# Six full expert tiles of the first five groups are placed beside the last group's norms, routing and scatter

## The chip, the cores and the metric

The kernel runs on one core of a Trainium2 chip. The metric is the device time of one execution in microseconds (us). The engines are TensorE (PE in the rows, its weight loads PEld), VectorE (DVE), ScalarE (ACT) and GpSimd (POOL); SyncE (SP) only issues transfers. Each engine works its own queue strictly in order and waits on semaphores; the queues are written out by the program.

## The reference

The input is `x` of 4 sequences x 1024 tokens x 256 features, all float32. Three things are computed on it.

- A decoder layer: a linear-time "flow" attention with 16 heads (sigmoid queries and keys, running sums over the tokens, causal within a sequence), a residual layer norm, a feed-forward of width 1024 with gelu, and a second residual layer norm. The result is added to `x` and normed a third time: `x = layernorm(x + attn_ref(x))`.
- A mixture of 8 experts: `logits = x @ router_w.T`, each token goes to the one expert with the largest logit, `h = square(relu(x @ expert_fc[e]))`, `out = h @ expert_proj[e].T`, with 1024 hidden units.
- A last residual layer norm: `layernorm(x + out)`.

The expert of a token is known only when its first three norms are done, so tokens must be sorted by expert in between.

## The kernel before, in words

**Groups and lags.** The 4096 tokens are worked in G = 8 groups of 512 (four chunks of 128 each). A group passes five stages, each one period behind the other (`LAG`): `a` projections and first sums, `p` masked scores and mixing, `b` the feed-forward, `c` second and third norm, new rows and logits, `d` choice of expert, counting and scatter. For each engine a list (`PE_ORDER`, `DVE_ORDER`, `ACT_ORDER`, `POOL_ORDER`, lines 70 to 100) gives the order of the steps in a period, and `all_groups` (line 104) writes out 12 periods: n = 0 to 11, a step of stage s working on group n - LAG[s]. In period 9 only the feed-forward of group 7, stage c of group 6 and stage d of group 5 are left; in period 10 stage c of group 7; in period 11 stage d of group 7.

**Sorting.** `routed_rows` in HBM has room for 32 tiles of 128 rows for each expert and one spare tile. Before group g is scattered into it, SP overwrites the tiles that the group might touch with an empty row (`empty_tiles`, line 318, eight transfers; its pair of semaphores `gone` makes it wait for the scatter of group g - 2). Stage d counts the tokens of each expert (`count`, line 603, on TensorE), VectorE gives each token its place (`place_rows`, line 1188), and POOL scatters four chunks with indirect transfers (`scatter`, line 909).

**Tile table.** When group 7 is counted, VectorE works out in 13 dependent steps (lines 1216 to 1232) how many tiles each expert has and, for 39 tile slots (32 + 7, enough for any routing), which expert and which tile of rows each one is. Semaphore `rt` counts these steps; `R_EXPERT` = 8 and `R_DONE` = 13 are the marks that SP and TensorE wait for.

**Expert tiles.** A tile j has slot s = j % 3. SP loads its rows (`load_rows`, line 356, after tile j - 3 is added up) and its expert's up weights, 1 MB (`load_up`, line 349, after the up products of tile j - 3). The projections of all eight experts, 1 MB each, stay in SBUF; SP loads them behind its last `empty_tiles` (line 341). TensorE transposes the rows (`turn_rows`, L626), makes the up products in two halves (`up`, L641), and one tile later the down products (`down`, L650). ScalarE copies the transposed rows and makes the relu (`take_rows`, `hidden`), VectorE squares (`square`, L1239), adds the rows and norms (`finish`, L1249 to L1260) with a power taken by POOL, and POOL stores the rows at their tokens' places (`store`, L937). The loop takes three tiles a turn. Before the first tile TensorE waits for `R_EXPERT` and for all projections, SP for `R_DONE`, the spare tile and all scatters.

**Memory.** The tiles of part 1 (`s1`) and part 2 (`s2`, the experts' tiles) lie over one another in SBUF; a block `beside_ffn` of 3072 elements keeps the projections off tiles that are still read. The down products use bank `pb`, which is the feed-forward's bank too.

Of the kernel before, what the change touches and what calls it, by code (L numbers as in the profile page):

```python
# [8 lines left out]
I32 = mybir.dt.int32  # L9
# [23 lines left out]
BESIDE_FFN = 3072  # L33


class Event:
# [42 lines left out]

DVE_ORDER = [  # L80
# [4 lines left out]
    ("p_mix", 3), ("a_comp", 0), ("c_choose", 0), ("b_add", 0),  # L85
]
# [8 lines left out]

POOL_ORDER = [
# [3 lines left out]
]  # L100
LAG = {"a": 0, "p": 1, "b": 2, "c": 3, "d": 4}


def all_groups(order, steps):

    for n in range(G + max(LAG.values())):
        for name, i in order:
            g = n - LAG[name[0]]
            if 0 <= g < G:
                steps[name](g, g % 2, i)  # L110


def build(nc, x_d, xT_d, wqkvo_d, bq_d, bk_d, bv_d, bo_d, g1_d, be1_d, w1_d, b1_d, w2_d, b2_d, g2_d, be2_d,
          g1c_d, be1c_d, rw_d, fc_d, pj_d, out_d):
    ctx = ExitStack()
    with ctx:
# [21 lines left out]
        tile_at, tile_at_i = sb("tile_at", [P, SLOTS]), sb("tile_at_i", [P, SLOTS], I32)  # L138

        part1 = ExitStack()

        def s1(name, shape, dt=F32):
            return sb(name, shape, dt, part1)
# [19 lines left out]
        empty = s1("empty", [P, ROW])  # L165
        wqkvo = s1("wqkvo", [P, 4, KT, D])
# [34 lines left out]
        count_up = s1("count_up", [P, L])  # L201
# [12 lines left out]
        actT = s2("actT", [P, 3, FE, P])  # L214
# [3 lines left out]
        count_i, filled = s2("count_i", [P, E], I32), s2("filled", [P, E])  # L218
        end, unused = s2("end", [P, E]), s2("unused", [P, E])
        passed, expert_f = s2("passed", [P, SLOTS, E]), s2("expert_f", [P, SLOTS])  # L220
        skipped, over = s2("skipped", [P, SLOTS, E]), s2("over", [P, SLOTS])
        expert, at_tile = s2("expert", [P, SLOTS], I32), s2("at_tile", [P, SLOTS], I32)
        fc = s2("fc", [P, 3, KT, HD])
        s2("beside_ffn", [P, BESIDE_FFN])
        pj = s2("pj", [P, E, FE, D])
        part2.close()

# [25 lines left out]
        scattered, gone = [sem("scattered0"), sem("scattered1")], [sem("gone0"), sem("gone1")]  # L253
# [28 lines left out]
        def _(sp):  # L282
# [35 lines left out]
            def empty_tiles(g, half):  # L318
                wait_scattered(sp, g, half)
                for e in range(E):  # L320
                    at = e * NT + g * NC
                    sp.dma_start(tiles_d[:, at:at + NC, :], empty[:].unsqueeze(1).broadcast_to([P, NC, ROW])).then_inc(gone[half], 16)
# [4 lines left out]
            for g in range(2):  # L327
                empty_tiles(g, g)
            load_xT(2, 0)
            for g in range(2, G + 2):  # L330
                if g + 1 < G:
                    load_xT(g + 1, (g + 1) % 2)
                if g < G:
                    load_x(g)
                if g >= 4:
                    empty_tiles(g - 2, g % 2)
# [3 lines left out]

            ev["h1b"].wait(sp, G - 1, NC)
            for e in range(E):
                load_expert(e)
# [5 lines left out]
            def load_up(t, s, e):  # L349
                if not isinstance(t, int):  # L350
                    M["up"].wait(sp, t * 3 + s - 3, 2)
                    apart(sp)
# [3 lines left out]
            def load_rows(t, s, n):  # L356
                if not isinstance(t, int):
# [8 lines left out]
            first_at = [of_tile(at_tile, s, E * NT) for s in range(3)]  # L366
# [3 lines left out]
            for s in range(3):  # L370
                load_rows(0, s, first_at[s])
            with sp.Fori(1, SLOTS // 3) as t:
# [8 lines left out]
        def _(pe):  # L381
# [204 lines left out]
            def route(g, half, c):  # L586

                ev["xr"].wait(pe, g, c + 1)
                ev["xatc"].wait_if_any(pe, g + 2, c + 1)
                ev["xrtc"].wait(pe, g, c)  # L590
# [12 lines left out]
            def count(g, half, _):  # L603
# [5 lines left out]
                for d in range(1, NC + 1):  # L609
# [5 lines left out]
            all_groups(PE_ORDER, {"a_proj": project, "a_dots1": dots1, "a_share1": share1, "a_dots2": dots2,  # L615
                            "a_comp": comp_carry, "p_share2": share2, "p_pairs": pairs, "p_mix": mix,
                            "b_turn": turn, "b_up": up_ffn, "b_down": down_ffn, "c_route": route, "c_logit": logit, "d_count": count})

            h_bank, x_bank, o_bank = (ps0, ps1), pa, pb

            def turn_rows(t, s):
                j = t * 3 + s
                pe.wait_ge(xs_in[s], t * 16 + 16)
# [21 lines left out]
            def down(t, s, own):  # L645
# [3 lines left out]
                for f in range(FE):  # L649
                    last = nc.tensor.matmul(o_bank[:, 0:D], actT[:, s, f, :], pj[:, bass.ds(own, 1), f, :].rearrange("p a n -> p (a n)"),  # L650
                                            start=(f == 0), stop=(f == FE - 1))
                last.then_inc(M["down"].sem, 1)

            pe.wait_ge(rt, R_EXPERT)
            for e in range(E):
                pe.wait_ge(experts_in[e], 16)
            turn_rows(0, 0)

            def three_tiles(t, first, last):
                before = None if first else expert_of(t * 3 - 1)  # L660
                for s in range(3):
# [6 lines left out]
                    elif not first:  # L668
# [4 lines left out]
            three_tiles(0, True, False)  # L673
            with pe.Fori(1, SLOTS // 3 - 1) as t:
                three_tiles(t, False, False)
            down(SLOTS // 3 - 1, 2, three_tiles(SLOTS // 3 - 1, False, True))

        @block.scalar
        def _(act):
# [76 lines left out]
            def turned_row(g, half, c):  # L756
# [5 lines left out]
            all_groups(ACT_ORDER, {"a_proj": squash, "a_dots2": exps,  # L762
                             "p_share2": split_q, "p_pairs": take_k, "p_mix": take_x, "b_turn": take_h, "b_up": gelu,
                             "c_row": take_row, "c_route": turned_row, "p_norm": norm1})

# [553 lines left out]
```

## Time and profile before

| what | value |
|---|---|
| median of 3 runs | 950.68 us (950.64 to 950.81) |
| profiled execution: own time, span | 950.89 us, 949.1 us |
| mean granted clock of TensorE | 0.943 of full speed |
| TensorE matmuls busy | 842.2 us, 89% |
| weight loads busy | 638.4 us, 67% |
| VectorE busy | 573.5 us, 60% |
| POOL busy | 311.6 us, 33% |
| ScalarE busy | 254.6 us, 27% |
| moved by transfers | 110.49 MB, mean 116 GB/s |

The span runs from the first to the last instruction; the profiled execution's own time is 1.8 us longer. All times in the rows are us from the span's start. A busy share is a mean over stages with different limits, so it does not say what bounds a given stretch: for that the slices and windows show where TensorE is idle, the chain of waits shows what ended last at each point, and the timelines give durations and, in square brackets, the idle time ahead of an instruction and what ended it.

### The profile page before, as it was taken

Reading aid. Unit: us, or ns where it says so; the run is one execution under the profiler, and the core shown is the slowest. Engines: PE = TensorE matmul, PEld = TensorE weight load, DVE = VectorE, ACT = ScalarE, POOL = GpSimd, SP = SyncE. Lnnn points to the kernel's source line nnn. Section 1 sums busy time; section 2 is a strip of 40 time slices with the busy share of each in tenths; the row PEclk is TensorE's granted clock in tenths of the full one; section 3 lists DMA queues with packets and bytes.
Section 4 is the critical chain, followed back from the end, with each engine's and each line's share of the span. In section 5 each row is a group of like instructions: output and inputs, shape, how many; then the busy total and the mean of one; then the engine's idle time right before and its main releaser. Section 6 shows DMA issues by size and latency. Waiting matters only on the chain.

```text
span 949.1 us, 18771 instructions
## 1 busy us (share of the span) xinstructions
PE 842.2 (89%) x6694; PEld 638.4 (67%) x6695; DVE 573.5 (60%) x1313; ACT 254.6 (27%) x460; POOL 311.6 (33%) x425
## 2 busy tenths in 40 slices
PE   6585799999999999999999999735999999999995
PEld 3343556566666666666566666525999999999994
DVE  6867567788877877887887745331344344434442
ACT  1120332522623524424424222211122112211220
POOL 8110411613523614515416436340222222222222
PEclk9577799999999999999999999856999999999998
DMA  8930000000001601602502405794455555555550
GB/s 260 319 114 1 1 23 2 1 1 26 21 2 29 219 2 44 205 2 65 162 1 96 131 9 195 231 389 176 159 177 169 194 180 168 175 201 166 169 171 1
DMA packets 69679, 110.49 MB, mean 116 GB/s; under 512 B 5229, under 2 KB 54255, under 8 KB 69616
## 3 DMA queue, kind: packets, MB, share of 16 engines
q1 hardware_dynamic: 66208, 101.17, 32.9%
q0 software_dynamic: 3408, 8.46, 2.4%
q8 instruction: 42, 0.69, 0.3%
q14 instruction: 21, 0.17, 0.1%
HBM read 66.94 MB, written 43.58 MB: 116 GB/s over the span
## 4 chain that ended last, share of the span: by engine, by line
PE 84%; DVE 6%; ACT 3%; issue 2%; DMA 2%; POOL 2%; POOLq 0%; DVEq 0%; SPq 0%; ACTq 0%
PE bank L641 15%; PE bank L650 14%; PE bank L571 12%; PE bank L580 11%; PE bank L398 6%; PE bank L533 4%; PE bank L548 4%; PE bank L501 3%; PE bank L404 3%; PE bank L422 2%; PE bank L525 2%; ACT xat L727 1%; PE bank L510 1%; PE bank L560 1%; PE bank L414 1%
## 5 line engine op out<-in xcount | busy, mean ns | idle before, releaser
L874 POOL TENSOR_TENSOR rstd<-vare,minus_half 128x1 f32<-128x1 f32 x96 | 66.4, 694 | 325.6 <-DVE vare L1122 324.8
L641 PEld LDWEIGHTS bank<-xsT,fc 128*128 128x128 f32 x1248 | 147.7, 195 | 3.8 <-issue 1.9
L641 PE MATMUL bank<-xsT,fc 128*128 128x128 f32 x1248 | 148.2, 278 | 1.4 <-issue 0.8
L650 PE MATMUL bank<-pj,actT 128*128 x624 | 141.3, 380 | 0.9 <-DVE res L1250 0.9
L650 PEld LDWEIGHTS bank<-pj,actT 128*128 128x128 f32 x624 | 115.5, 190 | 15.4 <-issue 1.3
L580 PE MATMUL bank<-w2s,hT 128*128 128x256 f32 x512 | 122.9, 383 | 0.4 <-ACT hT L746 0.4
L571 PE MATMUL bank<-n1T,w1s 128*128 128x512 f32 x256 | 122.2, 600 | 0.7 <-ACT n1T L741 0.7
L580 PEld LDWEIGHTS bank<-w2s,hT 128*128 128x128 f32 x512 | 93.3, 190 | 21.1 <-issue 5.9
L776 ACT ACTIVATE relu<-bank 128x512 f32<-128x512 f32 x78 | 46.6, 597 | 223.0 <-PE bank L641 204.1
L1112 DVE TENSOR_TENSOR sm<-bank,upto 128x512 f32<-128x512 f32 x128 | 79.4, 683 | 32.5 <-PE bank L501 32.5
L1239 DVE TENSOR_TENSOR actT<-bank,relu 128x512 f32<-128x512 f32 x78 | 53.8, 689 | 58.2 <-ACT relu L776 56.2
L934 POOL TENSOR_TENSOR mrstd<-mvare,minus_half 128x1 f32<-128x1 f32 x39 | 22.1, 566 | 193.2 <-DVE mvare L1257 193.2
L571 PEld LDWEIGHTS bank<-n1T,w1s 128*128 128x128 f32 x256 | 46.3, 191 | 39.2 <-issue 32.1
L398 PE MATMUL bank<-xT,wqkvo 128*128 128x512 f32 x128 | 62.1, 636 | 6.7 <-DMA xT<-in_xT 5.8
L1249 DVE COPY token<-xs 128x1 int32<-128x1 int32 x39 | 6.0, 154 | 97.7 <-PE bank L650 97.7
L746 ACT ACTIVATE hT<-bank,b1s 128x512 f32<-128x512 f32 x64 | 43.7, 683 | 75.2 <-PE bank L571 75.2
L937 POOL DMA_INDIRECT out_rows<-y,token x39 | 40.4, 1036 | 52.2 <-DVE y L1260 52.2
L398 PEld LDWEIGHTS bank<-xT,wqkvo 128*128 128x128 f32 x128 | 25.6, 204 | 38.6 <-issue 38.6
L533 PE MATMUL bank<-sm,vpad 128*32 128x128 f32 x1024 | 44.6, 285 | 5.3 <-DVE sm L1112 5.3
L548 PE MATMUL bank<-wqkvo,xat 128*128 128x256 f32 x128 | 37.0, 412 | 12.1 <-ACT xat L727 12.1
L501 PE MATMUL bank<-qm,kT 32*128 32x256 f32 x512 | 37.6, 408 | 9.4 <-DVE num L1041 5.3
L533 PEld LDWEIGHTS bank<-sm,vpad 128*32 128x32 f32 x1024 | 33.2, 112 | 15.9 <-issue 13.6
(179 smaller groups left out, 1207.9 us busy)
## 6 DMA issues: line engine op xcount, KB each, us to landing
fc<-in_fc SPq DMA_DIRECT2D x39, 1024.0 KB, 5.0
routed_rows<-empty SPq DMA_DIRECT2D x64, 520.0 KB, 6.7
pj<-in_pj SPq DMA_DIRECT2D x8, 1024.0 KB, 11.5
xs<-routed_rows SPq DMA_DIRECT2D x39, 130.0 KB, 2.0
xT<-in_xT SPq DMA_DIRECT2D x8, 512.0 KB, 6.8
x<-in_x SPq DMA_DIRECT2D x8, 512.0 KB, 4.0
wqkvo<-in_wqkvo SPq DMA_DIRECT2D x4, 256.0 KB, 4.1
w1s<-in_w SPq DMA_DIRECT2D x1, 1024.0 KB, 7.6
```

The costliest lines, as they stand in the source:

```text
L398: last = nc.tensor.matmul(BANK4[n][:], w[:, k, chunk(m)], xT[:, half, k, :], start=(k == 0), stop=(k == KT - 1))
L501: last = nc.tensor.matmul(BANK4[i][:, m * 2 * P:(m + 1) * 2 * P], kT[rows, half, m, chunk(c)], qm[rows, :, m, chunk(c)], start=True, stop= ...
L533: last = nc.tensor.matmul(pm[32 * j:32 * j + 32, chunk(m)], vpad[:, half, c, 4 * m + j, 32 * e:32 * e + 32], sm[:, j, 2 * m + e, :], start ...
L548: last = nc.tensor.matmul(pa[:, 0:D], xat[:, c % 2, m, :], wo[:, m, :], start=(m == 0), stop=(m == KT - 1))
L571: last = nc.tensor.matmul(pb[:], w1[:, k, chunk(f)], n1T[:, k, :], start=(k == 0), stop=(k == KT - 1))
L580: last = nc.tensor.matmul((po0, po1)[c // 2][:, (c % 2) * D:(c % 2) * D + D], hT[:, f % 2, chunk(c)], w2[:, f, :], start=(f == 0 and c % 2 ...
L641: last = nc.tensor.matmul(h_bank[n][:, chunk(f)], fc[:, s, k, chunk(4 * n + f)], xsT[:, k, :], start=(k == 0), stop=(k == KT - 1))
L650: last = nc.tensor.matmul(o_bank[:, 0:D], actT[:, s, f, :], pj[:, bass.ds(own, 1), f, :].rearrange("p a n -> p (a n)"), start=(f == 0), st ...
L776: nc.scalar.activation(relu[:, n], src[:], ACT.Relu).then_inc(M["relu"].sem, 1)
L874: nc.gpsimd.tensor_tensor(rstd[:, n, c], vare[:, n, c], minus_half[:], ALU.pow)\
L1112: nc.vector.tensor_tensor(sm[:, n], BANK4[n][:].rearrange("p (h t) -> p h t", h=4), upto[:].unsqueeze(1).broadcast_to([P, 4, P]), ALU.mult)\
L1239: nc.vector.tensor_tensor(actT[:, s, 4 * n:4 * n + 4, :].rearrange("p f t -> p (f t)"), src[:], relu[:, n], ALU.mult).then_inc(M["act"].se ...
```

## The change

**Order.** `all_groups` writes out periods 0 to 8 from the lists as before (`LAST_PERIODS` = 9). What is left, stages b to d of the last groups, follows from four new lists, one for each engine, in which steps of six expert tiles (`m_turn`, `m_up`, `m_down` on TensorE, `m_rows`, `m_hidden` on ScalarE, `m_square`, `m_finish` on VectorE, `m_store` on POOL) stand between them. On TensorE the first early tile stands behind the last down products of the feed-forward (`("b_down", 7, 7)`); ahead of it three pieces of group 6's routing are missing that were there before: its logits of chunks 2 and 3 and its transposition of chunk 3.

**Table in two parts.** When group 4 is counted (period 8), VectorE works out the full tiles of groups 0 to 4 for each expert (`early_tiles`: 13 steps, then 8 more that note what is taken) and the first six of them are tiles 0 to 5. When group 7 is counted, `late_tiles` (13 steps) gives the other 33 slots.

**Loads.** SP empties the tiles of group g in its turn g, without waiting for a scatter (each group has its own semaphore `gone[g]`). Behind the last attention norm, the five-group table and the scatters of groups 0 to 4 it loads rows and up weights of tiles 0 to 2, then all eight projections, then tiles 3 to 5, and waits for the late table and all scatters only ahead of tile 6.

**Memory.** Part 2 lies over the attention's tiles alone; feed-forward, second and third norm keep theirs. The third slot of the squared hidden units is the feed-forward's `hT`, down products go to bank `pc`, and `beside_ffn` is gone.

```diff
+EARLY, EARLY_GROUP = 6, 4
+LATE = SLOTS - EARLY
+LAST_PERIODS = G + 1
+PE_LAST = [
+    ("b_turn", 7, 0), ("b_up", 7, 0), ("d_count", 5, 0), ("b_up", 7, 1), ("b_down", 7, 0), ("c_route", 6, 0),
...
+    ("b_up", 7, 6), ("b_up", 7, 7), ("c_route", 6, 2), ("b_down", 7, 6), ("b_down", 7, 7), ("m_turn", 0, 0),
+    ("m_up", 0, 0), ("c_logit", 6, 2), ("m_turn", 1, 0), ("c_route", 6, 3), ("c_logit", 6, 3), ("m_up", 1, 0),
+    ("m_down", 0, 0), ("m_turn", 2, 0), ("d_count", 6, 0), ("m_up", 2, 0), ("c_route", 7, 0), ("m_down", 1, 0),
+    ("c_logit", 7, 0), ("c_route", 7, 1), ("c_logit", 7, 1), ("c_route", 7, 2), ("m_turn", 3, 0), ("c_logit", 7, 2),
+    ("m_up", 3, 0), ("c_route", 7, 3), ("c_logit", 7, 3), ("m_down", 2, 0), ("d_count", 7, 0), ("m_turn", 4, 0),
+    ("m_up", 4, 0), ("m_turn", 5, 0), ("m_down", 3, 0), ("m_up", 5, 0), ("m_down", 4, 0),
+]
+DVE_LAST = [
...
+    ("m_square", 0, 0), ("c_sum3", 7, 0), ("c_sum3", 7, 1), ("c_choose", 6, 0), ("c_sum2", 7, 2), ("m_square", 1, 0),
+    ("m_finish", 0, 0), ("c_sum2", 7, 3), ("d_count", 6, 0), ("c_sum3", 7, 2), ("c_sum3", 7, 3), ("m_square", 2, 0),
+    ("m_finish", 1, 0), ("m_square", 3, 0), ("c_choose", 7, 0), ("m_finish", 2, 0), ("d_count", 7, 0),
+    ("d_tiles", 7, 0), ("m_square", 4, 0), ("m_finish", 3, 0), ("m_square", 5, 0), ("m_finish", 4, 0),
+]
+POOL_LAST = [
...
+    ("c_sum3", 7, 0), ("c_sum2", 7, 2), ("c_sum3", 7, 1), ("m_store", 0, 0), ("c_sum2", 7, 3), ("c_sum3", 7, 2),
+    ("c_sum3", 7, 3), ("m_store", 1, 0), ("d_count", 6, 0), ("m_store", 2, 0), ("d_count", 7, 0), ("m_store", 3, 0),
+    ("m_store", 4, 0), ("m_store", 5, 0),
+]
-    for n in range(G + max(LAG.values())):
+    for n in range(LAST_PERIODS):
...
+    for name, g, i in last:
+        steps[name](g, g % 2, i)
...
-        s2("beside_ffn", [P, BESIDE_FFN])
...
-            def empty_tiles(g, half):
-                wait_scattered(sp, g, half)
+            def empty_tiles(g):
...
-                if g >= 4:
-                    empty_tiles(g - 2, g % 2)
+                load_x(g)
+                empty_tiles(g)
...
+            ev["h1b"].wait(sp, G - 1, NC)
+            sp.wait_ge(rt, R_EARLY)
+            for half, groups in ((0, EARLY_GROUP // 2 + 1), (1, EARLY_GROUP // 2)):
+                sp.wait_ge(scattered[half], 16 * NC * groups)
+            early = [(of_tile(expert, j, E - 1), of_tile(at_tile, j, E * NT)) for j in range(3)]
+            for s in range(3):
+                load_rows(0, s, early[s][1])
+                load_up(0, s, early[s][0])
+            for e in range(E):
+                load_expert(e)
+            early = [(of_tile(expert, j, E - 1), of_tile(at_tile, j, E * NT)) for j in range(3, 6)]
+            for s in range(3):
+                load_up(1, s, early[s][0])
+                load_rows(1, s, early[s][1])
             sp.wait_ge(rt, R_EXPERT)
-            for s in range(3):
-                load_up(0, s, of_tile(expert, s, E - 1))
+            late = [of_tile(expert, EARLY + s, E - 1) for s in range(3)]
+            for s in range(2):
+                load_up(2, s, late[s])
             sp.wait_ge(rt, R_DONE)
...
+            load_rows(2, 0, late_rows[0])
+            load_rows(2, 1, late_rows[1])
+            load_up(2, 2, late[2])
+            load_rows(2, 2, late_rows[2])
...
+            def early_down(j, half, _):
+                own = expert_of(j)
+                if j == 0:
+                    for e in range(E):
+                        pe.wait_ge(experts_in[e], 16)
+                down(j // 3, j % 3, own)
...
+            turn_rows(2, 0)
...
+                if g == EARLY_GROUP:
+                    early_tiles()
...
+            def early_tiles():
+                ev["acc"].wait(dve, EARLY_GROUP, 1)
+                step(nc.vector.tensor_tensor(filled[:], acc[:], begin_at[:], ALU.subtract))
+                step(nc.vector.tensor_scalar(count_i[:], filled[:], 0.0, None, ALU.add))
+                step(nc.vector.tensor_scalar(count_i[:], count_i[:], 7, None, ALU.arith_shift_right))
+                step(nc.vector.tensor_copy(filled[:], count_i[:]))
+                tiles(filled, lambda out: nc.vector.tensor_scalar(out, filled[:], -1.0, float(NT), ALU.mult, ALU.add),
+                      tile_at[:, 0:EARLY], 0, EARLY)
+                assert steps[0] == R_EARLY
+                step(nc.vector.tensor_tensor(taken[:], filled[:], end[:], ALU.subtract))
...
+                step(nc.vector.tensor_scalar(late_at[:], tile_at[:, 0:LATE], taken[:, 0:1], None, ALU.add))
```

## Rows read from the trace of the kernel before

**Rows 1.** The page's slices of TensorE: 40 equal parts, busy tenths.
```profile
PE   6585799999999999999999999735999999999995
```

**Rows 2.** Windows of the hole: busy us by engine, granted clock, DMA share, GB/s.
```profile
610.00:620.00 10.00, 2.82 (x10) 1.93 (x11) 8.62 (x33) 2.44 (x5) 5.69 (x10) 0.58 1.04 321
...
630.00:640.00 10.00, 0.00 (x0) 0.00 (x0) 2.88 (x10) 0.00 (x0) 3.94 (x4) 0.50 1.08 396
```

**Rows 3.** Chain of waits, 600 to 700 us: start, us, what.
```profile
603.98 0.22 PE bank L592 x2
...
605.93 0.34 PE bank L599 x4
...
606.28 1.84 PE bank L580 x8
...
630.26 1.04 POOL routed_rows L921
...
634.15 6.62 DMA routed_rows<-xrow,slot
...
649.86 0.67 PE bank L626 x2
...
651.09 6.17 PE bank L641 x32
...
691.17 0.22 PE bank L626 x2
...
691.39 3.46 PE bank L650 x16
...
694.85 3.57 PE bank L641 x32
```

**Rows 4.** Timeline of VectorE: start, us, line, form [idle before, its end].
```profile
529.57 2.48 DVE L1112 TENSOR_TENSOR sm<-bank,upto 128x512 f32<-128x512 f32 x4 [0.54 <-PE bank L501]
...
629.42 0.17 DVE L1218 TENSOR_SCALAR count_i<-filled 128x8 int32<-128x8 f32 x1
...
629.63 0.17 DVE L1219 TENSOR_SCALAR count_i<-count_i 128x8 int32<-128x8 int32 x1
...
665.79 0.15 DVE L1249 COPY token<-xs 128x1 int32<-128x1 int32 x1 [2.28 <-PE bank L650]
...
667.94 0.41 DVE L1260 TENSOR_SCALAR y<-res,mmv,mrstd 128x256 f32<-128x256 f32 x1 [0.69 <-POOL mrstd L934]
```

**Rows 5.** Timeline of TensorE, the same columns.
```profile
318.73 1.88 PE L398 MATMUL bank<-xT,wqkvo 128*128 128x512 f32 x4
...
523.81 1.04 PE L610 MATMUL bank<-onehot,ones 128*128 128x32 f32 x8
...
532.07 1.12 PE L533 MATMUL bank<-sm,vpad 128*32 128x128 f32 x32
...
535.53 0.61 PE L599 MATMUL bank<-rw,xrT 128*128 128x8 f32 x4 [0.47 <-ACT xrT L759]
```

**Rows 6.** Timeline of SP's transfers as issued: start, us from first to last issue, count.
```profile
233.99 1.36 SPq L292 DMA_DIRECT2D xT<-in_xT  x1
...
312.32 9.38 SPq L322 DMA_DIRECT2D routed_rows<-empty  x8
...
633.33 4.14 SPq L353 DMA_DIRECT2D fc<-in_fc  x3
...
666.52 0.34 SPq L360 DMA_DIRECT2D xs<-routed_rows  x1
```

**Rows 7.** Timeline of POOL, the last scaled norm of the attention.
```profile
576.32 0.72 POOL L892 TENSOR_TENSOR h1b<-hg,be1s 128x256 f32<-128x256 f32 x1
```

**Rows 8.** The page's groups: busy us and mean ns | idle before, releaser.
```profile
L937 POOL DMA_INDIRECT out_rows<-y,token x39 | 40.4, 1036 | 52.2 <-DVE y L1260 52.2
```

**Rows 9.** Line 921, the scatters of rows.
```profile
DMA to landing us min/median/max: 2.4/2.7/6.6
```

**Rows 10.** Line 360, the loads of row tiles.
```profile
DMA to landing us min/median/max: 2.0/2.0/8.7
```

More of the change, by code:

```diff
@@ L252, in build @@
         ids_next = sem("ids_next")
-        scattered, gone = [sem("scattered0"), sem("scattered1")], [sem("gone0"), sem("gone1")]
+        scattered, gone = [sem("scattered0"), sem("scattered1")], [sem(f"gone{g}") for g in range(G)]
         spare_in = sem("spare_in")
@@ L589, in route @@
                 ev["xatc"].wait_if_any(pe, g + 2, c + 1)
+                if g + 2 >= G and c == 0:
+                    ev["acc"].wait(pe, g - 1, 1)
                 ev["xrtc"].wait(pe, g, c)
@@ L613, in count @@
                 last.then_inc(S["count"], 1)
[L615 to L619, printed above, removed]
+            h_bank, x_bank, o_bank = (ps0, ps1), pa, pc
             def turn_rows(t, s):
                 j = t * 3 + s
+                if isinstance(t, int) and j == 0:
+                    ev["r1"].wait(pe, G - 1, NC)
+                    ev["sttmp"].wait(pe, G - 1, NC)
+                    ev["sm"].wait(pe, G - 1, 4 * NC)
                 pe.wait_ge(xs_in[s], t * 16 + 16)
@@ L667, in three_tiles @@
                         down(t, s - 1, before)
-                    elif not first:
+                    else:
                         down(t - 1, 2, before)
@@ L1222, in _ @@
-            step(nc.vector.tensor_tensor(passed[:], tile_at[:].unsqueeze(2).broadcast_to([P, SLOTS, E]),
-                                         over_t(end, SLOTS), ALU.is_ge))
-            step(nc.vector.tensor_reduce(expert_f[:], passed[:], AX_X, ALU.add))
-            step(nc.vector.tensor_scalar(expert[:], expert_f[:], float(E - 1), None, ALU.min))
-            assert steps[0] == R_EXPERT
-            step(nc.vector.tensor_scalar(unused[:], filled[:], -1.0, float(NT), ALU.mult, ALU.add))
@@ new lines, in late_tiles @@
+            def late_tiles(g, half, _):
+                ev["acc"].wait(dve, G - 1, 1)
+                assert steps[0] == R_EARLY + 8
+                step(nc.vector.tensor_tensor(filled[:], acc[:], begin_late[:], ALU.subtract))
+                step(nc.vector.tensor_scalar(count_i[:], filled[:], 0.0, None, ALU.add))
+                step(nc.vector.tensor_scalar(count_i[:], count_i[:], 7, None, ALU.arith_shift_right))
+                step(nc.vector.tensor_copy(filled[:], count_i[:]))
+                tiles(filled, lambda out: nc.vector.tensor_tensor(out, room[:], filled[:], ALU.subtract),
+                      late_at[:], EARLY, LATE)
+                assert steps[0] == R_DONE
@@ L1234, in square @@
             def square(t, s):
                 j = t * 3 + s
+                if isinstance(t, int) and j == 2:
+                    ev["w2"].wait(dve, G - 1, FT)
                 for n, src in enumerate((ps0, ps1)):
```

175 lines of the change are left out of this document (103 added, 72 removed), and 4 rows, old and new, of tables (DVE_LAST, POOL_LAST).

## The prediction

> **What bounds the kernel now.** I read the page's slices first: TensorE is busy at nine tenths or more through nearly the whole span after the start, with one hole, the digits 7, 3 and 5 [rows 1]. The windows of that stretch show what lies in it: from 610 to 620 us TensorE works 2.82 of 10 us, from 630 to 640 not at all, and the granted clock is at its lower level (0.50, the 1.2 GHz of the two) [rows 2]. The chain of waits names the reason: one thread of small steps of the last group. The last matmul of the last feed-forward ends at 608.12; then come norms, routing and the places; the last of four scatters is issued at 634.15 and lands 6.62 us later; the first expert tile's rows come in, and its transposition starts at 649.86 [rows 3]. Behind it the kernel is a steady train on TensorE, one tile every 7.25 us: transpositions 0.22, the up products 3.57, the down products 3.46, with nothing between them (the last three of the chain) [rows 3]. So what stands in the hole is worth its time only if TensorE has other work there, and expert work is the only kind left.
>
> **How the gain is measured.** From the transposition of tile 6 on, both kernels do the same thing, tile by tile. Before, the up products of tile 6 start at 694.85 with the down products of tile 5 still to do [rows 3]; afterwards the state at that point is the same. The predicted gain is the shift of this one instruction.
>
> **What is added ahead of the hole.** The first five groups' table (13 dependent VectorE steps) and the bookkeeping for the rest (8 more) stand right behind the places of group 4, so VectorE does them in the last attention period, ahead of the masked scores that TensorE needs. Steps of this kind follow one another at 0.21 us (629.42 to 629.63) [rows 4]: 21 x 0.21 = 4.4 us. VectorE waited 0.54 us there before the scores at 529.57, so they move by about 3.9. TensorE used those scores at 532.07, all four being ready just then (529.57 + 2.48), but it needs the last one only a third of the way through its 1.12 us [rows 4, 5]. I take 3.5 us. The bounds are 0 (TensorE has other work) and 4.4 (nothing covers it). TensorE's queue is in order and full after this, so nothing gives it back.
>
> The eight copies of empty rows of each group go out two groups earlier. On SP they now stand ahead of the token loads: a block takes 9.38 us of issuing, and the load of group 5 went out at 233.99 and is first used at 318.73 [rows 5, 6]. Its 85 us of lead hide the block; without that cover each would cost at most its 9.4 us. I count nothing.
>
> **The start of the early tiles.** In the last feed-forward period three logit and routing pieces move behind the first early tile: 0.34 + 0.22 + 0.34 = 0.9 us [rows 3]. So the first early transposition can start at 608.1 + 3.5 - 0.9 = 610.7. Are its data there? SP passes its first gate when the last attention norm is scaled: 576.32 + 0.72 [rows 7], plus 3.5, is 580.5. Six table reads follow; a read with its issue took 1.4 us (4.14 for three) [rows 6], so I allow 4 us for the six reads, 8 at most. From 584.5 on the ring carries three row tiles, three up weights and eight projections: 0.4 + 3.1 + 8.4 = 11.9 MB. At the 396 GB/s of the window at 630 that is 30 us, at the 321 of the window at 610 it is 37 [rows 2]. With 2 us to land the last projection is there between 617 and 624. It is first needed by the down products of tile 0 at 620.2 (sum below). I count no wait and keep 4 us as its upper end.
>
> **The filled stretch on TensorE**, in the order that is written out, from 610.7 to the transposition of tile 6:
> - six transpositions 1.3, six up products 21.4, five down products 17.3 [rows 3]
> - five routing transpositions 1.1 and six logits 2.0, at the full clock's 0.22 and 0.34 [rows 3]; two countings 2.1 (1.04 each) [rows 5]
> - waits that nothing covers: a logit right behind its own routing transposition waits 0.47 for ScalarE [rows 5], four times, one of them partly covered: 1.7. Up products right behind their own transposition wait 0.56 (650.53 to 651.09) [rows 3], at tiles 0 and 4: 1.1.
>
> Sum 48.0: tile 6 may be transposed at 658.7, and its up products start 0.22 + 0.56 later, at 659.5, if its rows are there. The register reads of each tile's expert number on TensorE cost nothing in the steady train, where queued products hide them; I count nothing here either.
>
> **The late rows**, the old thread, now interleaved. Added up in the same order, the down products of tile 2 end at 642.7. VectorE then finishes tile 2 (2.56 us: 665.79 to 667.94 + 0.41) [rows 4], places group 7 (five steps, 1.0 at 0.21) and is at 646.3; beside it the POOL queue stores tile 2 (1.04 of its own behind a wait) [rows 8]. So the group's first scatter is issued at about 648, the last 3.9 later (630.26 to 634.15) [rows 3], at 651.9. A scatter has landed in 2.7 us (median) and in 6.6 (the longest, under the projections' load) [rows 9]; row tiles in 2.0, the longest 8.7 [rows 10]. With 0.2 for the issue, tile 6 is there at 656.8 with both medians and at 660.7 with the slow scatter alone. Against the 658.7 at which TensorE asks for it the wait is 0 to 2.0; I take 1.0. The rest of the table (13 steps, under 6 us even at twice 0.21) is ready by 652 and does not decide.
>
> The longest of both landings would make it 667.4, a wait of 8.7 and a time of 924. That row was measured with three up weights queued ahead of the rows; here two stand ahead, issued some 4 us before. The Trainium skill (DMA: Bandwidth & Descriptors, section Queues, rings and completion order) says that a DMA engine takes turns between rings, packet by packet, and works one ring in order. By that rule the scatter, on POOL's ring, would not stand behind the two up weights at all, and only the row load would; the wait would be 0 and the time 915.3. The 6.6 us scatter speaks against taking the rule's result whole.
>
> **Sum.** Up products of tile 6 at 659.5 + 1.0 = 660.5 instead of 694.85: 34.35 us earlier. Of this the first transposition comes 39.2 earlier (649.86 to 610.7), the cold first up products (6.17 instead of 3.57) [rows 3] give back 2.6 more, and the routing, counting and waits that now stand between the tiles take the rest. The profiled execution took 950.89 (span 949.1 and 1.8 around it) and the median is 950.68, so the two differ by 0.2 and I take the shift from the median: 950.68 - 34.4 = 916.3 us.
>
> **Rivals.**
> 1. *The projections come late.* All eight are loaded behind the first rows and weights, and the first down products wait for all of them. For it: they are borderline by the sum above. Against: TensorE reaches that point 36 us after SP starts. Price: 4 us of wait; if the clock falls to its lower level in it, as it did in the hole, 2.6 more for one set of up products. Everything behind moves along: 920.3 to 923.
> 2. *The late rows come late.* The old thread runs through VectorE and POOL, both of which now hold early tiles' steps in order; the longest landings above give 924, with the lower clock 926.6. Against: the thread has 48 us here and took 41.7 alone (608.12 to 649.86), with TensorE's part of it at half clock.
> 3. *The train of tiles loses its lead* (slower than before). SP loads a tile's rows only when the tile three before it is added up: issue at 666.52, landing 2.0 later, used at about 669.4 (691.17 less three tiles) [rows 3, 6, 10], so there is 0.9 us to spare. If in the new loop this load came later by 0.9 + 1.04 us on each of 33 late tiles, the 34.4 us would be gone; from there on it is slower, at 2.5 us late 950.68 + 18 = about 969. Nothing in the change touches the order inside the loop, and the median landing is also the shortest, so it gets little.
> 4. *It does not fill the hole*, because the five-group table or scatter is not ready by 610. The scatter of group 4 was issued long before, in the attention period, and the table stands in that period too. If it were so, only the projections' earlier load would be left; with it the two longest landings would become median ones: 950.7 - (8.7 - 2.0) - (6.6 - 2.7) + 3.5 = about 944.
>
> **Chances.** Forecast 0.73 (912.5 to 919.5: 3.5 of table steps or none, 0 to 2 of late rows, up to 2 for the unseen reads). Rival 1: 0.12; rival 2: 0.09; rival 3: 0.04; rival 4: 0.02. The range for 8 in 10 runs from 912.5, where the table steps cost nothing, to 926, which takes in rivals 1 and 2. A change of 0.2% (1.9 us) is what a measurement of this kernel can tell. Faster 0.95, same 0.01, slower 0.04.
>
> **What would show it.** VectorE: 21 steps around 528, and the masked scores some 4 us later than the rest of that period; TensorE ahead of the scores' use idle 3 to 4 us. First expert transposition at about 610.7 on the old clock of the span, no idle piece over 2.5 us from there to tile 6, and the granted clock at 1.00 throughout. Down products of tile 0 wait for a semaphore of DMA only if rival 1 holds, the transposition of tile 6 for one of the row loads only if rival 2 does. Tile 6's up products near 660. The step between tiles still 7.25 us. I am wrong if the early tiles start after 615, or if any of those two waits is over 5 us.

## The result

The changed kernel takes **926.24 us** (median of 8 runs, 924.71 to 928.26) against 949.7 for the kernel before on the same chip (8 runs, 949.43 to 950.81): ratio 0.975, interval 0.9739 to 0.9761. The forecast was 916.3 with a range of 912.5 to 926. The profiled execution took 924.80 us with a span of 923.0. So the hole was filled, but the time is 9.9 us above the forecast, and just outside its range. The rest of this document is about those 10 us.

The page's slices of the changed kernel, TensorE and its granted clock; they answer [rows 1]:

```profile
PE   5485799999999999999999899989899999999994
...
PEclk9588899999999999999999999999999999999998
```

Windows of the changed kernel in the stretch of the old hole (columns as in [rows 2]):

```profile
610.00:620.00 10.00, 8.43 (x74) 8.00 (x72) 8.49 (x30) 3.65 (x8) 3.42 (x6) 1.00 1.09 361
...
630.00:640.00 10.00, 9.27 (x54) 8.41 (x53) 4.45 (x14) 2.48 (x7) 4.68 (x8) 0.85 0.48 160
...
660.00:670.00 10.00, 6.84 (x36) 5.92 (x35) 2.35 (x7) 0.90 (x2) 2.60 (x3) 0.88 0.76 280
```

The digits 7, 3 and 5 are gone. Three 8s are left: two in the old hole (600 to 623 and 646 to 669 us) and one ahead of it, from 508 to 531, where the table steps stand. TensorE works 8.43 and 9.27 of 10 us where it had worked 2.82 and 0.00. Most of what is missing in the hole stands in three places: idle time from 610 to 620, a granted clock of 0.85 from 630 to 640, and both from 660 to 670.

The chain of waits of the changed kernel (start, us, what) shows the same stretch one step at a time; it answers [rows 3]:

```profile
605.26 3.46 PE bank L638 x16
608.72 0.23 PE bank L686 x2
...
619.95 0.69 DVE act L1353
620.82 3.71 PE bank L711 x16
...
636.42 5.30 PE bank L701 x32
...
659.89 3.46 PE bank L711 x16
663.34 2.16 issue
665.50 0.42 PE bank L686 x2
...
666.91 5.44 PE bank L701 x32
...
676.02 3.57 PE bank L701 x32
```

The first early tile's transposition (L686) follows the last feed-forward matmul. The sets of up products (L701) at 636.42 and 666.91 take 5.30 and 5.44 us, where 3.57 is the size at full clock. In front of tile 6 there are 2.16 us for which the profile names no releaser. SP's queue does:

```profile
663.47 1.12 SPq L401 DMA_DIRECT2D xs<-routed_rows  x2
```

The rows of tile 6 go out at 663.47, when the last scatter has landed (issued at 656.67, landing 6.7 later); row loads landed in 1.9 to 2.0 us there, which gives 665.5, the moment of the transposition. So this is the wait for tile 6's rows. Behind it come another 1.00 us of waiting for ScalarE's copy, so that from 663.34 to 666.91 TensorE worked only for the transposition. From 672.35 on the train runs as before.

Timeline of TensorE in the changed kernel (start, us, line, form [idle before, its end]): the marks from which the terms below are read.

```profile
115.30 7.03 PE L456 MATMUL bank<-xT,wqkvo 128*128 128x512 f32 x16
...
531.06 2.98 PE L591 MATMUL bank<-sm,vpad 128*32 128x128 f32 x28 [1.90 <-DVE sm L1200]
...
574.55 0.66 PE L618 MATMUL bank<-ident,n 128*128 128x128 f32 x4 [0.19 <-ACT n L814]
...
608.56 0.38 PE L686 MATMUL bank<-ident,xs 128*128 128x128 f32 x2
...
620.82 3.71 PE L711 MATMUL bank<-pj,act 128*128 x16 [1.91 <-DVE act L1353]
...
683.10 3.73 PE L701 MATMUL bank<-xsT,fc 128*128 128x128 f32 x32
...
690.35 3.73 PE L701 MATMUL bank<-xsT,fc 128*128 128x128 f32 x32
```

POOL's timeline in the changed kernel, the store of early tile 2 and the last group's first scatter:

```profile
650.53 1.04 POOL L1018 DMA_INDIRECT out_rows<-y,token  x1 [1.35 <-DVE slot L1289]
...
652.77 1.04 POOL L1005 DMA_INDIRECT routed_rows<-xrow,slot  x1 [0.86 <-POOL xrow L998]
```

The slots of the last group were done (VectorE's L1289, at 650.38) before the store began, so the store holds the first scatter back.

The two marks of the kernel before that 115.30 and 574.55 answer to, from the same view:

```profile
118.36 7.03 PE L398 MATMUL bank<-xT,wqkvo 128*128 128x512 f32 x16
...
573.08 0.66 PE L560 MATMUL bank<-ident,n 128*128 128x128 f32 x4 [0.17 <-ACT n L735]
```

The predicted shift of tile 6 was 34.35 us; the two profiled executions differ by 950.89 - 924.80 = 26.09. The difference of 8.3 splits like this:

| term | predicted | measured | lost |
|---|---|---|---|
| first early transposition | 610.7 | 608.56 | -2.1 |
| wait for the projections at the first down products | 0 | 1.91 | 1.9 |
| up products of tile 3 at the lower clock | 3.57 | 5.28 (636.28 to 641.56) | 1.7 |
| the rest from the first transposition until TensorE is ready for tile 6 | 48.0 | 663.34 - 608.56 - 1.91 - 1.71 = 51.2 | 3.2 |
| wait for tile 6's rows | 1.0 | 2.16 | 1.2 |
| transposition of tile 6 to its up products | 0.78 | 1.41 | 0.6 |
| up products of tile 6 at the lower clock | 3.57 | 5.44 | 1.9 |
| sum | | | 8.4 |

The first term has two parts. Group 2's projections start at 115.30 instead of 118.36, 3.06 us earlier. In the changed kernel and the runs below with the same code up to there this mark lies between 115.30 and 118.36, so it differs between executions, and shifts are best read from it. The profiled execution has the earliest mark of all: that the first term came out ahead is luck. Read so, the stretch to the last feed-forward's transposition is 574.55 - 115.30 = 459.25 after and 573.08 - 118.36 = 454.72 before: the table steps cost 4.5 us, not 3.5. The median of the changed kernel is another 1.4 us above its profiled execution. The 1.7 at tile 3 is in part chance too, as the experiments will show: kernels that are written alike up to this point have it in some profiles and not in others.

### The profile page after: what moved, and what is told of

Same layout as the page of the kernel before. It is cut to its first block, busy times and chain, and to the rows that moved or that the text cites. A ratio compares the mean times of both kernels' runs of the same rounds, so it can differ in the third digit from the quotient of the medians.

```text
span 923.0 us, 18688 instructions
## 1 busy us (share of the span) xinstructions
PE 838.1 (91%) x6694; PEld 634.7 (69%) x6695; DVE 579.1 (63%) x1334; ACT 254.6 (28%) x460; POOL 312.5 (34%) x425
## 4 chain that ended last, share of the span: by engine, by line
PE 84%; DVE 8%; ACT 3%; issue 2%; POOL 1%; DMA 0%; POOLq 0%; DVEq 0%; SPq 0%; ACTq 0%
PE bank L701 15%; PE bank L711 15%; PE bank L629 12%; PE bank L638 11%; PE bank L456 6%; PE bank L591 5%; PE bank L606 4%; PE bank L559 3%; PE bank L462 3%; PE bank L480 2%; PE bank L583 2%; ACT xat L806 1%; PE bank L568 1%; PE bank L618 1%; DVE cc L1085 1%
## 5 line engine op out<-in xcount | busy, mean ns | idle before, releaser
L701 PEld LDWEIGHTS bank<-xsT,fc 128*128 128x128 f32 x1248 | 148.3, 195 | 4.4 <-issue 2.7
L701 PE MATMUL bank<-xsT,fc 128*128 128x128 f32 x1248 | 149.4, 279 | 2.1 <-ACT xsT L844 1.6
L711 PE MATMUL bank<-pj,act 128*128 x416 | 94.3, 380 | 1.9 <-DVE act L1353 1.9
L711 PEld LDWEIGHTS bank<-pj,act 128*128 128x128 f32 x416 | 77.0, 190 | 11.7 <-issue 2.3
L1353 DVE TENSOR_TENSOR act<-bank,relu 128x512 f32<-128x512 f32 x52 | 35.6, 689 | 32.5 <-ACT relu L851 31.7
L711 PE MATMUL bank<-pj,hT 128*128 x208 | 47.2, 380 | 1.2 <-DVE res L1364 0.9
```

Of the source, the lines that this page charges most:

```text
L701: last = nc.tensor.matmul(h_bank[n][:, chunk(f)], fc[:, s, k, chunk(4 * n + f)], xsT[:, k, :], start=(k == 0), stop=(k == KT - 1))
L711: last = nc.tensor.matmul(o_bank[:, 0:D], actT[s][:, f, :], rows, start=(f == 0), stop=(f == FE - 1))
```

## The experiments

The kernel before, timed beside each of these, had medians of 949.3 to 950.7 us. Each edit is on the changed kernel, if nothing else is said. The code shown is shortened to what changes, and of the lists only the steps around the change are shown.

### The table steps at the last group

```diff
 def place_rows(g, half, _):      # VectorE, group 4
...
-    if g == EARLY_GROUP:
-        early_tiles()
...
 def mix(g, half, c):             # VectorE, group 7, chunk 1
...
+    if g == EARLY_GROUP + 3 and c == 1:
+        early_tiles()
```

> The changed kernel with one edit: the 21 table steps of the first five groups stand on VectorE behind the mixing of chunk 1 of group 7, where VectorE was idle for 9.0 us before the change, instead of behind the places of group 4. Theory: at the old place they cost 4.5 us, 1.9 of TensorE waiting for masked scores and the rest the lower granted clock that followed (531.0 to 534.4 us); so the first transposition of the last feed-forward comes at about 570 instead of 574.6, no lower clock near 531, and the median falls by 4 to 5 us to about 921.7. Rival: the last attention period is set by TensorE's own work and the steps only show there; then the median stays within 1 us of 926.2.

Measured: 921.64 us (919.14 to 922.77, 5 runs), ratio 0.9691 (0.9674 to 0.9709). TensorE's timeline of this run:

```profile
118.26 7.03 PE L456 MATMUL bank<-xT,wqkvo 128*128 128x512 f32 x16
...
573.07 0.66 PE L618 MATMUL bank<-ident,n 128*128 128x128 f32 x4 [0.18 <-ACT n L814]
...
619.13 3.72 PE L711 MATMUL bank<-pj,act 128*128 x16 [1.71 <-DMA pj<-in_pj]
...
662.28 0.41 PE L686 MATMUL bank<-ident,xs 128*128 128x128 f32 x2 [2.28 <-issue]
663.69 6.63 PE L701 MATMUL bank<-xsT,fc 128*128 128x128 f32 x32 [1.00 <-ACT xsT L844]
```

573.07 - 118.26 = 454.81: the 4.5 us are gone, and the median is 4.6 lower. In the changed kernel the steps had cost a wait of 1.90 at 531.06, and the 32 products behind it ran at the lower clock (granted 0.54 from 530.9 to 534.6; 2.98 us and more, against 1.12 in [rows 5]). Here the profile names the projections for the wait at the first down products, where before it had named VectorE's L1353.

### The last group's routing and scatter first

```diff
 PE_LAST:   - m_up 3, c_route (7,3), c_logit (7,3), m_down 2, d_count 7
            + c_route (7,3), c_logit (7,3), m_up 3, d_count 7, m_down 2
 DVE_LAST:  - m_square 3, c_choose 7, m_finish 2, d_count 7, d_tiles 7
            + c_choose 7, m_square 3, d_count 7, d_tiles 7, m_finish 2
 POOL_LAST: - m_store 2, d_count 7
            + d_count 7, m_store 2
```

> The changed kernel with the last group's thread drawn ahead of the early tiles' steps: TensorE routes chunk 3 and makes its logits ahead of the up products of tile 3 and counts group 7 ahead of the down products of tile 2, VectorE places group 7 and makes the late table ahead of finishing tile 2, POOL scatters group 7 ahead of storing tile 2. Theory: TensorE's 2.2 us ahead of the transposition of tile 6 are the late rows, and the lower clock right behind it (667.6 to 671.0) is its consequence; with the scatter some 6 us earlier both go, 4 to 4.7 us in all, median about 922. Rival: the wait moves, as VectorE then holds the finish of tile 2 behind POOL's scatter; median within 1 us of 926.2, with a new wait of the down products.

Measured: 924.13 us (922.11 to 925.16, 5 runs), ratio 0.9728 (0.9711 to 0.9744), 2.1 less instead of about 4. TensorE's timeline of this run:

```profile
638.87 6.61 PE L701 MATMUL bank<-xsT,fc 128*128 128x128 f32 x32
...
665.54 0.38 PE L686 MATMUL bank<-ident,xs 128*128 128x128 f32 x2
666.45 3.81 PE L701 MATMUL bank<-xsT,fc 128*128 128x128 f32 x32 [0.52 <-issue]
```

The landing of its last group's four scatters (shortest, median, longest):

```profile
DMA to landing us min/median/max: 2.4/2.5/2.7
```

Tile 6's transposition waits for nothing now, and its up products run at full clock. But the up products of tile 3, now behind more pieces of routing in a row, take 6.61 us where the changed kernel's profile has 5.45, so 1.2 us of the gain are lost to the lower clock again. Whether the new order is the reason is not shown: one profile of each is all there is.

### The two up weights behind the rows of tile 6

```diff
-            for s in range(2):
-                load_up(2, s, late[s])
             sp.wait_ge(rt, R_DONE)
 ...
             load_rows(2, 0, late_rows[0])
+            load_up(2, 0, late[0])
+            load_up(2, 1, late[1])
             load_rows(2, 1, late_rows[1])
```

> The changed kernel with the up weights of tiles 6 and 7 (1 MB each) loaded behind the rows of tile 6 instead of ahead of the wait for the scatters. Theory: the scatter of group 7 took 6.4 us (median of its four) because these two loads ran on the same DMA engines; without them it lands in about 2.7, the rows of tile 6 come about 4 us earlier, at 661.5, TensorE's wait at the transposition goes, and the up products of tile 6 wait for their weights instead, until about 665.5: median 924 to 926. Rival: the scatter is slow by itself; then it still lands in over 6 us, the rows come at 665.5 as now, the weights at about 669, and the median rises by 2 to 3 us.

Measured: 925.05 us (923.05 to 925.69, 4 runs), ratio 0.9736 (0.9717 to 0.9755). The landing of the last group's scatters in the changed kernel:

```profile
DMA to landing us min/median/max: 2.6/6.4/6.7
```

The same of this kernel:

```profile
DMA to landing us min/median/max: 2.5/2.7/3.5
```

Its TensorE timeline:

```profile
664.11 0.38 PE L686 MATMUL bank<-ident,xs 128*128 128x128 f32 x2
666.91 5.47 PE L701 MATMUL bank<-xsT,fc 128*128 128x128 f32 x32 [2.42 <-DMA fc<-in_fc]
```

With the weights out of the way the scatters land in 2.7 instead of 6.4, and the rows of tile 6 are in time, as the theory had it. What is late next is what was moved: the up products wait 2.42 us for their weights and run at the lower clock. That the weights slow the scatter is shown; the place for these loads is somewhere else.

### The six tiles behind the old thread

In all four lists every `m_` step stands behind the last of the others, so the tiles are ready early but interleaved with nothing.

> The changed kernel with nothing interleaved: in the four last lists all steps of the six early tiles stand behind all steps of the last groups; tables and loads stay as they are. Theory: the old hole had two halves, the thread of norms, routing and counting (608 to 629) and the scatter and row load (629 to 650); early tiles ready in SBUF fill the second half without any interleaving. First expert transposition at about 629, up products of tile 6 at about 676 against 668.8 (counting the slow clock) in the changed kernel: median about 934, so that some 16 of the 24 us come from this half. Rival: the interleaving carries the gain; then the time is 945 or more.

Measured: 935.9 us (935.25 to 938.28, 4 runs), ratio 0.986 (0.984 to 0.988). TensorE's timeline of this run:

```profile
632.09 0.67 PE L686 MATMUL bank<-ident,xs 128*128 128x128 f32 x2
```

The window of the routing in it (columns as in [rows 2]):

```profile
610.00:620.00 10.00, 3.19 (x16) 3.00 (x16) 9.16 (x37) 1.58 (x3) 4.54 (x8) 0.68 0.98 309
```

So 13.4 of the 23 us (949.3 - 935.9; the theory had some 16) come from having tiles ready for the second half of the hole, when the last scatter and the row loads are under way, and 9.7 (935.9 - 926.2) from interleaving tiles with norms and routing. The 13.4 are what is left when the table steps are paid for. While nothing is interleaved the clock is low in the first half (0.68 from 610 to 620), as before (0.58).

### The earlier projections alone

The kernel before, with `empty_tiles(g)` in SP's turn g and a semaphore `gone` for each group; no early tiles.

> The kernel before with one part of the change alone: SyncE empties group g's tiles in its turn g, with no wait for a scatter, so the loads of the projections no longer queue behind the scatter of group 5; there are no early tiles. Theory (the half of the hole that ready tiles fill is set by the two weight loads that share the queues with the last scatter): the projections load from about 577 us instead of 610, the last scatter and the row load land in 2.7 and 2.0 us instead of 6.6 and 8.7, up products of the first tile 10.6 us earlier, median about 939. Rival: the thread of the last group itself sets the first tile, then 947 or more.

Measured: 945.43 us (943.41 to 949.87, 5 runs), ratio 0.996 (0.9932 to 0.9989). Neither the theory's 939 nor the rival's 947 or more. The landing of the last two groups' scatters in the kernel before (628 to 645 us):

```profile
DMA to landing us min/median/max: 5.7/6.0/6.6
```

The same stretch of this kernel:

```profile
DMA to landing us min/median/max: 2.5/2.7/6.7
```

SP's transfers in it:

```profile
577.38 16.57 SPq L336 DMA_DIRECT2D pj<-in_pj  x8
633.07 3.19 SPq L350 DMA_DIRECT2D fc<-in_fc  x3
641.41 1.40 SPq L357 DMA_DIRECT2D xs<-routed_rows  x3
```

Its TensorE timeline:

```profile
645.20 0.66 PE L623 MATMUL bank<-ident,xs 128*128 128x128 f32 x2 [16.45 <-DMA xs<-routed_rows]
```

With the projections loaded 32 us earlier (577.38 instead of 609.89) most scatters land in 2.7 instead of 6.0, but the longest still takes 6.7, and SP passes its wait for them 6.95 us after the last is issued (634.46): the up weights, issued at 633.07, stand beside it. So the 6.6 us scatter of [rows 9] was not the projections' doing alone. Only the row load's share of the expected gain came: the first tile's rows are transposed at 645.20 instead of 649.86, 4.7 us earlier; the medians differ by 4.2.

### Two projections ahead of SP's wait

```diff
             ev["h1b"].wait(sp, G - 1, NC)
+            for e in range(2):
+                load_expert(e)
             sp.wait_ge(rt, R_EARLY)
 ...
-            for e in range(E):
+            for e in range(2, E):
```

> The changed kernel, with the loads of two of the eight projections put ahead of SyncE's wait for the scatter of group 4 (578.5 us instead of 585.7), the rows and up weights of the first three tiles behind them. Theory (the first early tile's down products wait 1.9 us at 618.9 for the end of the projections' loads, which run at the queues' rate and so end as much earlier as they start earlier): that wait goes, first early transposition not later than 608.6, median 924.3 (1.9 less). Rival: the profile's own name for that wait is right (VectorE's L1353), and nothing changes: 926.

Measured: 923.34 us (921.67 to 924.24, 4 runs), ratio 0.9713 (0.969 to 0.9735). TensorE's timeline (the lines of this kernel are two further on):

```profile
611.53 0.38 PE L688 MATMUL bank<-ident,xs 128*128 128x128 f32 x2
...
618.07 3.82 PE L703 MATMUL bank<-xsT,fc 128*128 128x128 f32 x32
621.72 3.62 PE L713 MATMUL bank<-pj,act 128*128 x16
```

The wait is gone: from the first transposition to the first down products it is 10.19 us instead of 12.26. This also settles the name. The changed kernel's profile put the 1.91 us down to VectorE's L1353, but that line's piece for tile 0 had ended at 614.67 there:

```profile
613.98 0.69 DVE L1353 TENSOR_TENSOR act<-bank,relu 128x512 f32<-128x512 f32 x1 [0.94 <-ACT relu L851]
```

The wait was for the projections. The first transposition itself is later here, against the expectation; the mark of 115.30 lies at 118.36 in this run, and from the mark it is 493.2 us against 493.3, so nothing moved there. The median gained 2.9, one more than the wait. In the profile the up products of tile 3 run at full clock here (3.82 us against 5.45), 1.6 us that the edit need not have brought.

### The mends together

```diff
 the table steps at the last group and the two projections first, as above, and
 DVE_LAST:  - c_choose 7, m_finish 2, d_count 7, d_tiles 7
            + c_choose 7, d_count 7, d_tiles 7, m_finish 2
 POOL_LAST: - m_store 2, d_count 7
            + d_count 7, m_store 2
```

> Three mends of the changed kernel together: the table steps at the last group instead of group 4, two projections ahead of SyncE's wait, and on VectorE and GpSimd the last group's slots and scatter ahead of the finish and store of early tile 2 (on TensorE nothing is moved). Theory: the first gives 4.5, the second 1.9, the third lets the last scatter start about 3.9 us earlier (slots at 648.8 instead of 650.3, not behind the store), which takes the 3.2 us of waits in front of tile 6 and the 1.7 us of low clock behind them: 926.2 less 4.5, 1.9, and 3 to 5: 915 to 917. Rival: the low clock stays, only at another place, as it did with the routing put first on TensorE: 918 to 920.

Measured: 918.84 us (918.5 to 919.8, 4 runs), ratio 0.9675 (0.9655 to 0.9694): the rival's 918 to 920, not the theory's 915 to 917. TensorE's timeline of this run:

```profile
648.48 0.44 PE L688 MATMUL bank<-ident,xs 128*128 128x128 f32 x2 [2.84 <-DMA xs<-routed_rows]
649.33 5.12 PE L713 MATMUL bank<-pj,act 128*128 x16 [0.41 <-issue]
```

SP's transfer of the rows that it waits for:

```profile
646.33 0.35 SPq L401 DMA_DIRECT2D xs<-routed_rows  x1
```

Tile 6 no longer waits, but tile 5 does: `m_finish` of tile 2 now stands behind the table steps on VectorE, and it frees the row buffer that tile 5 needs. The down products behind the wait run at the lower clock. That is what the rival said: the low clock stays, at another place.

With the up weights of tile 7 behind the row tile of tile 6 as well:

> As the kernel with the three mends, and the up weights of tile 7 loaded behind the row tile of tile 6, so that one load of weights instead of two stands beside the last scatter. Theory: if the last scatter with the three mends has spare time, the same within 1 us; if its rows are still what tile 6 waits for, up to 2 us less, 913 to 915. Rival: the up products of tile 7 now wait for their weights, 1 to 3 us more.

Measured: 920.52 us (918.21 to 921.5, 4 runs), ratio 0.9692 (0.9672 to 0.9713); the ranges of the two overlap. The median is 1.7 higher, but the rival's wait for the weights of tile 7 is not there: its up products follow the work before them directly (669.13). The transposition of tile 5 waits 2.87 us here too, though with full clock behind it: the down products that follow take 3.71 us.

### The down products of tile 3 into the new wait

```diff
 PE_LAST: - m_turn 5, m_down 3, m_up 5
          + m_down 3, m_turn 5, m_up 5
```

> The kernel with the three mends, and on TensorE the down products of early tile 3 ahead of the transposition of early tile 5. Theory: the third mend moved a wait: VectorE's finish of tile 2 behind the table steps frees the row buffer of tile 5 late (its load issues at 646.3), and TensorE stood 2.84 us at its transposition and then 1.4 us at low clock; with the down products in that place (they can start at 646.2, when tile 2's residual is read) 3.5 us less than the kernel with the three mends: 915.3. Rival: tile 6's rows, loaded at 655.5 there, are what comes last now, and 1 to 2 us are lost again: 916.5 to 917.5.

Measured: 916.91 us (915.65 to 918.42, 5 runs), ratio 0.9639 (0.9626 to 0.9652). By its number this is the rival's (916.5 to 917.5), but not by its cause: tile 6 does not wait for rows here. The wait that the edit was made for shrinks as the theory had it, but the profile shows the up products of tile 3, at full clock in the run before (3.82 us), at the lower clock (5.45), although both kernels are written alike up to there. With the up weights of tile 7 moved too:

> As the one before, with the up weights of tile 7 loaded behind the row tile of tile 6. Theory: the last scatter stands beside one weight load, not two, and tile 6's rows come 0.5 to 1.2 us earlier: 914.5 if they were what came last, the same as the one before if not. Rival: weights of tile 7 come late at its up products: 1 to 2 us more than the one before.

Measured: **916.72 us** (915.75 to 918.5, 5 runs), ratio 0.9643 (0.9628 to 0.9657): no difference from the one before. These two are the best versions, 9.3 and 9.5 us under the changed kernel. TensorE's slices in the last one:

```profile
PE   5576699999999999999999999999999999999994
```

Its TensorE timeline:

```profile
649.19 3.71 PE L713 MATMUL bank<-pj,act 128*128 x16 [0.71 <-DVE res L1366]
...
660.74 0.38 PE L688 MATMUL bank<-ident,xs 128*128 128x128 f32 x2
661.64 3.81 PE L703 MATMUL bank<-xsT,fc 128*128 128x128 f32 x32 [0.52 <-issue]
```

No 8 is left in the hole. The 2.84 us wait is 0.71, and tile 6 is ready when TensorE asks for it. What stays is one set of up products at the lower clock, those of tile 3 behind the routing (5.44 us; the window from 630 to 640 has a clock of 0.83).

## Why the prediction was right, and where it was off

The mechanism held: ready expert tiles filled the hole. The size did not: the time lies just outside the stated range (926.24 against 926), and the likeliest case, 912.5 to 919.5, was missed by 6.7 us. Several terms of the sum were too small. By steps:

- **The hole and what fills it: right.** The first transposition came at 608.56 (610.7 predicted; counted from the mark it was 493.3 us behind it where the sum had 492.3, so the lead of 2.1 is the luck of this execution), the step between late tiles stayed 7.25 (683.10 to 690.35), and the ready tiles were there in time. Rivals 3 and 4 did not happen.
- **The table steps: too small, 4.5 for 3.5.** VectorE's rows were as read, 21 steps at 0.21. Of TensorE I had expected 3 to 4 us of waiting ahead of the scores' use; it waited 1.90. I had taken the products behind the wait at the 1.12 us of [rows 5]; they ran at the lower clock, and that makes up the rest.
- **The projections: cost put at nothing, 1.9 measured.** Rival 1's wait happened at under half of its price, without the clock falling behind it. The sum had shown it as borderline (617 to 624 against 620.2), and the value taken was the low end.
- **The filled stretch: 48.0 was too small by 3.2,** in steps of 0.1 to 0.6 us where one instruction hands over to another. The pieces had been taken from the steady train and added up; between routing and tiles they don't follow one another so closely. A logit, for example, starts 0.89 us ahead of the down products behind it (642.42 to 643.31), where 0.34 was counted.
- **The late rows: 2.2 instead of 1.0.** POOL's store of tile 2 delayed the scatter, and the scatters landed in 6.4. The sum with the slow scatter alone had given a wait of 2.0; I had taken the middle between that and none. Rival 2's wait happened with a quarter of its price (2.16 of 8.7) and with the lower clock that it had named; that the total of 926.24 lies so near its 926.6 is coincidence, as the rest came from other terms. The Trainium skill (DMA: Bandwidth & Descriptors, section Queues, rings and completion order) has a DMA engine take turns between rings; the forecast weighed the reading that a scatter would then not feel the up weights. It does: 6.4 us beside two of them, 2.7 without. Taking turns can itself be what makes it slow; no run here separates that from standing behind.
- **The cause of the slow scatter in [rows 9]: wrong in part.** I called the 6.6 us "under the projections' load". With the projections long loaded the last scatter still took 6.7; up weights issued next to it are enough, as the changed kernel shows too when they are moved (2.7).
- **The lower clock inside the filled stretch: not in the sum at all.** It took 1.7 at tile 3 and 1.9 at tile 6. The text had expected 1.00 throughout, and had priced the clock only in the rivals. This is the step that the forecast put at nothing without a reason.

The experiments give most of this back piece by piece: 4.6 for the table steps, 2.9 with the projections first and, with the late thread and the order around tile 5, 9.5 in all. They do not show why the clock falls at tile 3 in some profiles (its up products 5.45, 6.61, 5.45 and 5.44 us in four of them) and not in five others (3.82). All but the 6.61 have the same routing in front, and some are written alike up to there with either outcome, so the edits are not what decides it; what does stays open.

## What to carry to other kernels

A sum of durations taken from a steady train came out too small for the same pieces interleaved with a thread of short dependent steps: 48.0 became 51.2, with the waits that the sum had overlooked and the lower clock not counted. A wait that was taken away in an in-order queue showed the next one behind it (at tile 6 the weights when the rows were in time, then the rows of tile 5 when tile 6 had both), so look at once which buffer the moved step frees. A load that is not yet needed is best kept away from a short transfer that the next step waits for: two 1 MB loads made a scatter take 6.4 us instead of 2.7.

## What the runs showed of the hardware

- A short stall of a busy TensorE cost more than its length in five of the ten waits of 1.7 to 2.9 us in the filled stretches. Behind waits of 2.16, 2.28, 2.35, 2.42 and 2.84 us (the first three with another 1.00 of waiting behind the transposition) the next large set of products took 5.44, 6.63, 5.44, 5.47 and 5.12 us, where such sets take 3.73 (up) and 3.62 (down) in the train; the granted clock was at its lower level of 1.2 GHz there (0.51 from 667.6 to 671.0 in the changed kernel). It is no fixed price: behind the four waits of 1.71 to 1.91 at the projections and behind the 2.87 at tile 5 of one kernel the products took 3.71 to 3.72.
- The lower clock also came without a long stall: the up products of tile 3 took 5.45 us behind waits of 0.47 us and less with small matmuls between them, and 3.82 in other executions of instructions written alike.
- Executions of the same instructions differ by some 3 us in the first 118 us: group 2's projections start between 115.30 and 118.36, and the granted clock differs there (from 80 to 100 us it was 0.66 in three profiles and 0.74 in the others). The runs of the changed kernel spread over 3.55 us, so a profile of one execution can be off its median by more than the effects of some edits.
- The profile named the wrong releaser for one wait in the changed kernel (VectorE, done with that tile at 614.67, 6.15 us before the wait ended), and the right one (the projections' load) in a kernel that differs elsewhere. A wait on two things is to be checked against when each ended.
